# Second attention of a two-block kernel: keys and values kept as rows of parts in DRAM and loaded in five transfers

## The edit

`kv_parts` becomes (2, tokens/2, 4, 2, 128): for values (0) and keys (1), each pair of tokens has its parts side by side in the order of the stacked matmul, and a fourth row of zeros (values) or of the key rows' fourth slot. The zeros are written once, at the start, in four transfers of 512 KB from `WT`. A tile is stored by six transfers instead of one, and a batch loaded by five instead of 24: one for the keys, with all 128 partitions, and one for each head of a group for the values. The clearing of `KS` (2 transfers of 512 KB) goes. The queue stores the third pair of batches in two halves around the load of batch 2, and loads batches 4 and 6 ahead of the expert weights. Side jobs of VectorE, ScalarE, TensorE and GpSimd move to other groups and units.

```diff
-        N_CLEAR = 2 * GPB + 2
+        N_CLEAR = 2 * GPB
@@ sync
             sp.dma_start(scratch["zero"], WT[:, :, :].rearrange("p r n -> p (r n)")).then_inc(s["zeros_out"], 16)
+            for k in range(2):
+                for half in range(2):
+                    rows = scratch["kv"][k, half * TOK // 4:(half + 1) * TOK // 4, 3, :, :]
+                    sp.dma_start(rows.rearrange("(p n) h c -> p n (h c)", n=TOK // 4 // 128),
+                                 WT[:, :, :].rearrange("p r n -> p (r n)").rearrange("p (n s) -> p n s", s=S)
+                                 ).then_inc(s["zeros_out"], 16)
@@ kv_store, kv_load
                     sp.wait_ge(s["kvs_ready"], t + 1)
-                    sp.dma_start(scratch["kv"][:, t * D:(t + 1) * D, :].rearrange("o p c -> p o c"),
-                                 kvs[:, t % KVR, :, :].bitcast(fp32)).then_inc(kv_out[t % KVR], 16)
+                    for k, parts in enumerate(((0, 1, 0), (2, 2, 3))):
+                        for o, part in enumerate(parts):
+                            sp.dma_start(scratch["kv"][k, t * D // 2:(t + 1) * D // 2, o, :, :],
+                                         kvs[:, t % KVR, part, :].bitcast(fp32)
+                                         ).then_inc(kv_out[t % KVR], 16)
...
-                for j in heads:
-                    for dst, parts in ((VS[:, b % 2, :, j, :], (0, 1, 0)), (KS[:, b % 2, :, :], (2, 2, 3))):
-                        for n, o in enumerate(parts):
-                            src = scratch["kv"][o, b * S:(b + 1) * S, :].rearrange(
-                                "(g j d h) c -> j d g (h c)", j=HPG, d=DH, h=2)[j]
-                            sp.dma_start(dst[32 * j + DH * n:32 * j + DH * n + DH].bitcast(fp32), src
-                                         ).then_inc(kv_in[b], 16)
+                keys, values = (scratch["kv"][k, b * S // 2:(b + 1) * S // 2, :, :, :].rearrange(
+                    "(g r) o h c -> (r o) g (h c)", g=GPB) for k in (1, 0))
+                sp.dma_start(KS[:, b % 2, :, :].bitcast(fp32), keys).then_inc(kv_in[b], 16)
+                for j in range(HPG):
+                    rows = slice(32 * j, 32 * j + 32)
+                    sp.dma_start(VS[rows, b % 2, :, j, :].bitcast(fp32), values[rows]).then_inc(kv_in[b], 16)
@@ order of the queue
             load_experts_1(0)
-            kv_store(2)
+            kv_store(2, 0)
             kv_load(2)
+            kv_store(2, 1)
             attention_out(0)
             kv_load(3)
             attention_out(1)
+            kv_load(4)
             load_experts_1(1)
-            kv_load(4)
             attention_out(2)
             kv_store(3)
             kv_load(5)
             attention_out(3)
+            kv_load(6)
             load_experts_1(2)
-            kv_load(6)
@@ VectorE, gate_rows of the first stage
-                dve.wait_ge(s["zeros_out"], 16)
+                dve.wait_ge(s["zeros_out"], 80)
@@ VectorE, keys and values of tiles 8 to 15
+            values_at = (1, 2, 5, 6, 11, 12, 14, 15)
+            parts_at = (1, 3, 6, 7, 12, 13, 15, 16)
-                if g in (1, 2, 4, 5):
-                    kv_values((NP - 2) * TPP + (1, 2, 4, 5).index(g))
-                if g in (9, 11, 13, 15):
-                    kv_values((NP - 1) * TPP + g // 2 - 4)
...
-                if g in (1, 2, 4, 5):
-                    kv_parts((NP - 2) * TPP + (1, 2, 4, 5).index(g))
-                if g in (10, 12, 14, 16):
-                    kv_parts((NP - 1) * TPP + g // 2 - 5)
@@ TensorE
                     if i == 1:
-                        if g in (0, 3):
-                            project_kv(2 * NP - 4 + g // 3)
-                        if g in (8, 12):
-                            project_kv(2 * NP - 2 + g // 12)
+                        if g in (0, 4):
+                            project_kv(2 * NP - 4 + g // 4)
+                        if g in (10, 13):
+                            project_kv(2 * NP - 2 + g // 13)
```

More of the change, by code:

```diff
@@ L344, in kv_store, with kv_load @@
                     sp.wait_ge(s["kvs_ready"], t + 1)
-                    sp.dma_start(scratch["kv"][:, t * D:(t + 1) * D, :].rearrange("o p c -> p o c"),
-                                 kvs[:, t % KVR, :, :].bitcast(fp32)).then_inc(kv_out[t % KVR], 16)
-            def kv_load(b, heads=range(HPG)):
+                    for k, parts in enumerate(((0, 1, 0), (2, 2, 3))):
[3 more added lines that the diff above has]
+                                         ).then_inc(kv_out[t % KVR], 16)
+            def kv_load(b):
                 for t in (TPB * b, TPB * b + 1):
-                    sp.wait_ge(kv_out[t % KVR], 16 * (t // KVR + 1))
+                    sp.wait_ge(kv_out[t % KVR], 96 * (t // KVR + 1))
                 if b < 2:
@@ L368, in kv_clear @@
                     sp.wait_ge(s["c0_read"], B)
[L369 to L373, removed]
+                    sp.wait_ge(s["zeros_out"], 80)
+                dst = VS[:, n // GPB, n % GPB, :, :].rearrange("p j s -> p (j s)")
                 sp.dma_start(dst.bitcast(fp32), scratch["zero"]).then_inc(s["kv_clear"], 16)
@@ L401, in _ @@
                         kv_clear(e - GR)
-                    if p == 1 and e < GR + 2:
-                        kv_clear(e + GR)
                     if p >= 2 and e == GR + 1:
@@ L575, in _ @@
             for g in range(NG):
-                if g == 4:
+                if g == 5:
                     root(2, NP - 1)
@@ L589, in _ @@
                     i = g - GPP * p
[L590 to L593, removed]
+                    if i in (10, 13):
+                        attention_residual(2 * p + i // 13)
+                if g in (20, 28):
+                    low_input(1, g // 28)
             for n in range(NP * C1):
@@ L741, in kv_parts @@
                 if t >= KVR:
-                    dve.wait_ge(kv_out[t % KVR], 16 * (t // KVR))
+                    dve.wait_ge(kv_out[t % KVR], 96 * (t // KVR))
                 link(v.tensor_copy(kvs[:, t % KVR, 0:4:2, :], kvf[:, t % 2, :, :]))
@@ L966, in _, with tile_step @@
                 maxima(k)
+            def tile_step(g, groups, step):
+                if g in groups:
+                    step(2 * TPP + groups.index(g))
+            values_at = (1, 2, 5, 6, 11, 12, 14, 15)
+            parts_at = (1, 3, 6, 7, 12, 13, 15, 16)
             for g in range(NG):
@@ L970, in _ @@
                     gate_experts(0, NP - 1)
-                if g in (1, 2, 4, 5):
-                    kv_values((NP - 2) * TPP + (1, 2, 4, 5).index(g))
-                if g in (9, 11, 13, 15):
-                    kv_values((NP - 1) * TPP + g // 2 - 4)
+                if g in (20, 28):
+                    router_logits(1, g // 28)
+                tile_step(g, parts_at[1::2], lambda t: kv_parts(2 * t - 2 * TPP + 1))
+                tile_step(g, values_at[0::2], lambda t: kv_values(2 * t - 2 * TPP))
                 if g + 1 < NG:
@@ L978, in _ @@
                     denominators(g - 1)
-                if g in (1, 2, 4, 5):
-                    kv_parts((NP - 2) * TPP + (1, 2, 4, 5).index(g))
-                if g in (10, 12, 14, 16):
-                    kv_parts((NP - 1) * TPP + g // 2 - 5)
-                if g in (12, 14):
-                    ln_stats(3, 0, g // 2 - 6)
+                if g in (12, 15):
+                    ln_stats(3, 0, g // 15)
                 if g in (20, 22):
                     ln_stats(3, 1, g // 2 - 10)
-                if g in (21, 27):
-                    router_logits(1, g // 27)
+                if g in (4, 5):
+                    ln_stats(2, NP - 1, g - 4)
                 if g + 1 < NG:
                     maxima(UPG * g + LEAD + 2)
-                if g == 2:
+                if g == 3:
                     add_experts(0, NP - 1)
[L993 to L996, removed]
+                if g in (7, 8):
+                    ln_apply(2, NP - 1, g - 7)
                 if g in (16, 17):
                     ln_apply(3, 0, g - 16)
[L999 to L1002, removed]
+                if g in (23, 24):
+                    ln_apply(3, 1, g - 23)
+                tile_step(g, parts_at[0::2], lambda t: kv_parts(2 * t - 2 * TPP))
+                tile_step(g, values_at[1::2], lambda t: kv_values(2 * t - 2 * TPP + 1))
+                if g + 1 < NG:
+                    maxima(UPG * g + LEAD + 3)
+                if g in (21, 22, 23):
+                    router_weights(1, 0, g - 21)
                 if g in (29, 30, 31):
                     router_weights(1, 1, g - 29)
-                if g + 1 < NG:
-                    maxima(UPG * g + LEAD + 3)
             denominators(NG - 1)
@@ L1245, in _ @@
                         outputs(g - 3)
[L1246 to L1252, removed]
+                    if i == 3:
+                        if g == 17:
                             queries_out(NP - 1)
[L1254 to L1257, removed]
+                        if g in (18, 26):
+                            modulate(3, g // 26)
```

(39 more changed lines are left out.)

## What the kernel has to compute

```python
def _L1_attn_ref(x, Wq, bq, Wk, bk, Wv, bv, temperature):
    b, t, d = x.shape
    h = temperature.shape[0]            # 16 heads
    dh = d // h                         # 8
    q = (x @ Wq + bq).reshape(b, h, dh, t)
    k = (x @ Wk + bk).reshape(b, h, dh, t)
    v = (x @ Wv + bv).reshape(b, h, dh, t)
    attn = jnp.einsum('bhdt,bhds->bhts', k, v) * temperature
    attn = jax.nn.softmax(attn, axis=-1)
    out = jnp.einsum('bhdt,bhts->bhds', q, attn)
    return out.reshape(b, t, d)

h = _layernorm(x) * (1 + ca) + sa
x = x + ga * _L1_attn_ref(h, ...)
```

## The kernel as it stood

| what | before |
|---|---|
| median of 3 runs | 467.43 us (466.91 to 468.55) |
| the profiled execution: its own time, its span | 464.08 us, 462.3 us |
| granted TensorE clock, mean | 0.973 |
| busy share of TensorE, VectorE, ScalarE, GpSimd | 89%, 77%, 69%, 55% |
| `VS<-kv_parts`, `KS<-kv_parts` transfers | 96 and 96, of 32 KB |
| `kv_parts<-kvs` transfers | 16 of 256 KB, 2.9 us from issue to landing |
| `zero_rows<-WT` transfer | 1 of 512 KB, 3.0 us from issue to landing |
| TensorE busy in slices 17 to 28 of 40 (11.56 us each) | 9 8 8 6 7 9 8 9 6 8 9 7 tenths |
| GB/s in the first five slices | 182, 265, 115, 2, 0 |

### Profiler output for the unedited kernel

How to read it: one execution, slowest core, us unless ns; L and a number is a source line. 1 busy time by engine, 2 the same in 40 slices (tenths; PEclk the granted TensorE clock), 3 DMA queues, 4 the chain that set the end, 5 groups by cost and what they waited for, 6 DMA issues and landing times.

```text
span 462.3 us, 7936 instructions
## 1 busy us (share of the span) xinstructions
PE 411.7 (89%) x2208; PEld 291.2 (63%) x2208; DVE 355.4 (77%) x923; ACT 318.5 (69%) x930; POOL 253.8 (55%) x277
## 2 busy tenths in 40 slices
PE   8978879899699889988679896897999999999995
PEld 6666757687587667655345444554567777788783
DVE  5768786877998869888948795598856798879763
ACT  4466559788678667776759696798984575686452
POOL 3303257888776777722534364444437874666663
PEclk9999998999999999999979897999999999999998
DMA  6830024374033144350332442621315343433640
GB/s 182 265 115 2 0 94 136 137 283 156 22 112 95 31 151 127 113 153 25 91 89 63 127 134 73 140 70 47 81 46 170 119 137 97 131 118 98 190 124 23
DMA packets 48170, 50.47 MB, mean 109 GB/s; under 512 B 6644, under 2 KB 34876, under 8 KB 48128
## 3 DMA queue, kind: packets, MB, share of 16 engines
q1 hardware_dynamic: 48128, 49.98, 36.0%
HBM read 43.00 MB, written 6.96 MB: 108 GB/s over the span
## 4 chain that ended last, share of the span: by engine, by line
PE 17%; POOL 11%; issue 7%; DVE 7%; ACT 7%; SPq 4%; DMA 3%; POOLq 0%; DVEq 0%
POOL hidl L512 10%; ACT EX L1240 5%; PE P L1590 4%; PE P L1607 4%; SPq L362 3%; DVE nm L955 3%; PE P L1597 3%; PE P L1316 2%; PE P L1318 1%; PE P L1317 1%; DMA attention_rows<-O 1%; PE P L1458 1%; DMA KS<-kv_parts 1%; DVE tmp L1024 1%; DMA kv_parts<-kvs 1%
## 5 line engine op out<-in xcount | busy, mean ns | idle before, releaser
L512 POOL TENSOR_TENSOR hidl<-tmp,hidh 128x512 fp32r<-128x512 f32 x116 | 149.3, 1298 | 66.0 <-ACT hidh L1181 60.7
L1240 ACT ACTIVATE EX<-P 128x256 f32<-128x256 f32 x256 | 95.5, 400 | 29.6 <-PE P L1597 29.3
L1181 ACT ACTIVATE hidh<-tmp 128x512 fp32r<-128x512 f32 (+1 forms) x116 | 73.3, 632 | 59.8 <-DVE tmp L920 29.1
L955 DVE TENSOR_REDUCE nm<-P 128x2 fp32r<-128x512 f32 x128 | 82.8, 680 | 29.3 <-PE P L1590 28.2
L1316 PE MATMUL P<-XH,WH 128*128 128x512 f32 x172 | 74.7, 434 | 4.9 <-DVE tmp L920 3.1
L556 POOL TENSOR_TENSOR qs<-qT,rz 128x128 f32<-128x128 f32 x64 | 25.7, 423 | 82.1 <-DVE rz L963 82.1
L1590 PE MATMUL P<-VS,KS 128*128 128x512 f32 x128 | 60.2, 470 | 10.1 <-DMA KS<-kv_parts 8.4
L1318 PE MATMUL P<-XL,WH 128*128 128x512 f32 x172 | 68.3, 397 | 0.0
L1317 PE MATMUL P<-XH,WL 128*128 128x512 f32 x172 | 67.9, 395 | 0.0
L920 DVE TENSOR_TENSOR tmp<-P,G 128x512 f32<-128x512 f32 x64 | 43.3, 685 | 19.6 <-issue 9.7
L1240 ACT ACTIVATION_READ_ACCUMULATOR EX<-P 128x1 f32 x256 | 57.4, 224 | 0.0
(11 more groups left out here) (144 smaller groups left out, 721.2 us busy)
## 6 DMA issues: line engine op xcount, KB each, us to landing
G<-gate_rows SPq DMA_DIRECT2D x56, 256.0 KB, 3.6
VS<-zero_rows SPq DMA_DIRECT2D x8, 512.0 KB, 5.3
kv_parts<-kvs SPq DMA_DIRECT2D x16, 256.0 KB, 2.9
VS<-kv_parts SPq DMA_DIRECT2D x96, 32.0 KB
KS<-kv_parts SPq DMA_DIRECT2D x96, 32.0 KB
G<-gate_rows SPq DMA_DIRECT2D x8, 224.0 KB, 3.0
G<-gate_rows SPq DMA_DIRECT2D x8, 192.0 KB, 3.3
G<-gate_rows SPq DMA_DIRECT2D x8, 160.0 KB, 3.4
```

Source lines behind the costliest of these rows:

```text
L512: nc.gpsimd.tensor_tensor(hidl[:, u % 4, :], source, hidh[:, u % 4, :].bitcast(fp32), ALU.subtract).then_inc(s["low_ready"], 1)
L955: v.tensor_reduce(nm1[:, k // UPG % 4, k % UPG, :], P[:, bank_s1(k), :].rearrange("p (j s) -> p j s", j=2), AX.X, ALU.max, negate=True).th ...
L1181: sc.activation(hidh[k, u % 4, :], source[k], ACT.Copy).then_inc(s["high_ready"], 1)
L1240: last = sc.activation(ex1(g, j)[:, h * S:(h + 1) * S], P[:, bank_s1(k), n * S:(n + 1) * S], ACT.Exp, accum_out=Z1[:, g % 4, j, h:h + 1])
```

## A guess before measuring

In the second attention TensorE and ScalarE were taken as nearly full, broken by the load of keys and values. From 467.4 us, minus 11.5 (8.5 waits, 3 clock) plus 4 (zero writes) gave 460 us, range 453 to 467.

## Timing with the edit

New time over old: 1.0155, so slower.

| what | before | after |
|---|---|---|
| median, four runs beside each other | 467.17 us (461.99 to 468.55) | 473.59 us (470.69 to 476.62) |
| ratio after / before, 95% interval | | 1.0155 (1.0104 to 1.0206) |
| the profiled execution: its own time, its span | 464.08 us, 462.3 us | 476.62 us, 474.8 us |
| granted clock, mean | 0.973 | 0.952 |

The change made the kernel 1.5% slower.

The account below looks back on a forecast made before the run.

Parts of the forecast that it names:

- I count both waits as gone: 8.5 us: Second attention: TensorE's two waits for the load of keys and values vanish, saving about 8.5 us of idle time.
- 3 us of clock: Second attention: the low granted clock after the two waits costs 6.6 us, about half hidden by ScalarE; another 3 us saved.
- The sum: Whole kernel: 467.4 - 11.5 + 4 gives 460 us.
- The wait at batch 2: Second attention: batch 2 no longer waits for tiles 10 and 11; counted within the 8.5 us of both waits.
- about 2 us of queue time, mostly off the path: Transfer queue: every stored tile takes six issues instead of one, adding about 2 us, mostly off the path.
- plus 4 us: Start: VectorE's gate rows wait for all five zero writes, a stall of 4 to 5 us; most stays, plus 4 us.
- the strongest way to slower: Zero writes at half rate stall VectorE some 12 us; batch 5's late load keeps 4 us of gaps; near 471 us.
- The moved side jobs I take as even.: Side jobs moved to other places: taken as neither gain nor loss.
- All of slower: Whole kernel: the outcome that the change makes it slower, given a chance of 0.09.

## Looking back

### Why the prediction was wrong

The main cause is one place in the queue. In the changed kernel the load of batch 5 is issued behind the stores of tiles 12 to 15, and these stores had grown from 4 issues to 24. TensorE waited 9.1 us for the load and then ran at half clock, and the step from one group's output to the next took 16.0 us instead of 4.2. With the load put ahead of the stores and nothing else altered, the changed kernel took 460.4 us instead of 473.6, with a ratio to before of 0.9882 (0.9824 to 0.9941) where the change as made had 1.0155 (1.0104 to 1.0206). In a pair of kernels timed side by side, both with the zero rows written late, the same two swapped lines took the time from 469.2 to 458.4 us.

Point by point:

- *"I count both waits as gone: 8.5 us"* and 3 us of clock with them. The prediction took both of TensorE's waits for keys (at batches 2 and 5) as removed. This is the step that failed. The wait at batch 5 went from 3.8 to 9.1 us. From the first store issue to the arrival of its data three parts follow each other: four stores with a wait for tile 15, 4.3 us, became 24 store issues, 16.1 us; 24 load issues, here 9.7 us, became five, 2.5 us; and the last piece waited for, 2.2 us from its issue to landing, took 4.6 us. In all about 15.8 us became 22.9. The sum asked how long the load takes, and not what stands ahead of it.
- *The wait at batch 2* did go, since its load no longer waits for tiles 10 and 11 and their stores, but its worth did not arrive. From the output of group 0 to that of group 16 the stage took 68.4 us before and 68.7 us after the change: 7.5 us were gained up to group 5, around the old wait, and 7.8 us lost from there to group 16. With the old layout put back into the new schedule the stretch also took 68.7 us, so the layout does not make this loss. Side jobs were moved into these groups; that they make it was not tested.
- *A tile's six store issues are "about 2 us of queue time, mostly off the path".* The price came from the rows of the load issues, 0.35 us each. A new store issue occupies the queue for 0.60 us and the next starts 0.645 us after it, so a tile costs 3.9 us, and the four tiles ahead of batch 5 took 16.1 us; one old store of four times the bytes took about 0.49 us. For a pair of batches (four tiles, two loads) the queue spends 16.1 + 2 x 2.5 = 21 us in the new layout and 4 x 0.49 + 2 x 8.3 = 18.6 us in the old one. Fewer issues in all (136 against 208), but no time saved. And the stores were on the path: the chain of work that ended last spends 6% of the span in their issue.
- *The clock after a wait costs about 3 us.* That was sized about rightly for batch 5: in the kernel before, the output of group 18 followed that of group 16 after 13.4 us with the 3.8 us wait, and after 8.1 us with the load put first and nothing waited for. The place cost 5.3 us, 1.5 us beside the wait; for the wait at batch 2 no run shows the clock's share by itself. But the term came with the opposite sign at batch 5: the step from group 16 to group 17 took 16.0 us after the change and 4.2 us with the load issued first, so the 9.1 us wait cost 11.8 us; the mean clock was 0.66 over the 16 us around it, and 1.00 with the load issued first. The Trainium skill, page "TensorE: Matmul & The Clock Gate", section "Part 1: The HAM clock gate", describes a clock gate whose half rate returns when TensorE goes idle. The traces agree at this place: in every run with a wait of 2.9 us or more at batch 5, the mean clock of the stretch after it was 0.79 or less.
- *The zero writes: VectorE stalls 4 to 5 us at the start, "plus 4 us".* The mechanism was right. VectorE's wait ahead of the gate rows rose from 2.0 to 6.2 us, by 4.2 us, not by the 12 us of the strongest way to slower. The clock, which the prediction left out here, fell too: its mean from 20 to 40 us was 0.74, where before had 1.00. The first gate rows went out 4.9 us later than before (66.1 for 61.2 us), and 2.3 to 3.1 us later than with the zero rows written late, in whose traces the first 20 us already ran at a mean clock of 0.91. Of the whole time, late writes took off 2.0 us where batch 5's load is put first (timed side by side) and about 2.3 us, by the ratios to before, where it is not, so the 4 us were about twice too much; both pairs have overlapping intervals.
- *"The moved side jobs I take as even."* Not tested by themselves. With the old layout back and the new schedule (queue order and side jobs) kept, the kernel took 461.0 us beside 465.3 of before (0.9891). With batch 5's load put first in both, the new schedule took 455.2 us and the old one, which still waits 3.2 us at batch 2, 461.6 us. So queue order and side jobs together gained 4.3 and 6.4 us; the share of each stays open, and the 7.8 us lost after group 5 speak against taking the side jobs as even everywhere.
- *The strongest way to slower* named the right place, the load of batch 5 behind 24 store issues, with 471 us; it kept 4 us of the gaps where 9.1 us came, and put 12 us on the start where VectorE's wait rose by 4.2 us. All of slower had been given a chance of 0.09, though the order of the two steps stood in the diff and the rows for a price were there: at even 0.35 us an issue, 24 stores are 8 us, as long as the load issues that the change took away.

### What to carry to other kernels

When many transfers share one queue, count issue time and not bytes, and ask for each load what is issued between the moment it is allowed and its own turn. A load that is already allowed belongs ahead of stores that nobody waits for yet: here this was worth 11 to 13 us in the new layout and 4.4 us in the kernel before, without any new layout. Splitting a store so that a load can be one piece moves the issue time from the one to the other, so price the new shape of transfer before relying on it.

### What the runs showed of the hardware

- The time that a transfer holds the queue did not follow its size. A store of 256 KB from 128 partitions, four pieces each, held it for 0.43 us (median); a store of 64 KB whose DRAM side is 64 rows of two pieces held it for 0.60 us; loads of 32, 128 and 512 KB for 0.30, 0.43 and 0.40 us. Why the smaller store is the dearest was not tried; its form (rows cut in two on the DRAM side only) is the visible difference. The Trainium skill, page "DMA: Bandwidth & Descriptors", section "Issuing engines are not separate DMA queues", calls the time to initiate a transfer "usually small relative to the DMA itself". These stores landed 2.0 us after issue, so 0.60 us is no small part, and with many in a row it is the issue time that counts.
- The kernel before and the kernel with the old layout in the new schedule differ by 2 us in the first gate rows (61.24 and 63.19 us), though neither has extra zero writes; the granted clock of the first 20 us was 1.00 in the one and 0.91 in the other. What set it is open, so differences of 2 us between single traces prove little here.
- A wait costs more than its length: one of 2.9 us cost 5.2 us (old layout in the new schedule), one of 3.8 us cost 5.3 us (the kernel before) and one of 9.1 us cost 11.8 us (the changed kernel), each beside the same kernel with the load put first. That is 1.5 to 2.7 us on top, with mean clocks of 0.66 to 0.79 over the 16 us around it.
